# Every engine loop of a 16-head attention kernel written out as a straight program

## The chip, the core and the metric

The kernel runs on one core of one Trainium2 chip. The metric is the device time of one execution in microseconds, as the median of several runs.

## The reference

The input `x` has 1024 tokens of width 128; the context has 6404 rows of width 128. What is computed is, in order:

```python
x = x + L0_xattn(layernorm(x), ctx, ctx)   # 16 heads of 8, 1024 queries on 6404 keys, softmax, output projection
x = x + L0_ffn(layernorm(x))               # 8 experts of rank 16, the best 2 of each token
x = x + L1_xattn(layernorm(x), ctx)        # y = x + causal self attention (16 heads of 64, one shared k and v)
                                           #       + swiglu feed-forward; then 16-head cross attention on ctx
x = x + L1_ffn(layernorm(x))               # feed-forward on weights and activations rounded to a grid
```

Each attention is

```python
sim = jnp.einsum('bhid,bjd->bhij', q, k)
attn = jax.nn.softmax(sim, axis=-1)
out = jnp.einsum('bhij,bjd->bhid', attn, v)
```

## The kernel before

Each engine has a program of its own, and the programs meet only at semaphores; each wait names the count that the semaphore has to reach. The first attention runs in 8 blocks (four heads side by side, half of the queries at a time), each over 51 tiles of 128 keys; the causal attention and the last cross attention run head by head. For each tile of keys TensorE makes scores, ScalarE takes exp of them, and TensorE multiplies the result with v; between these, TensorE makes the next block's or head's scores in the other orientation, and VectorE reduces them to the row maxima which, split in parts, are added to that block's queries as a shift. So the last reductions of a block are followed by a turn on TensorE and copies on ScalarE or VectorE before the next block's scores can start. The sums of probabilities of the last attention are kept by VectorE and GpSimd. Blocks, heads and groups of tiles are loops on every engine; inside them addresses and wait counts are worked out in registers from the loop's index.

Of the kernel before, what the change touches and what calls it, by code (L numbers as in the profile page):

```python
# [31 lines left out]
NT = T // P  # L32
CTX = 6404
KT = -(-CTX // P)
CTXP = KT * P
HALF = 512
H = 16
# [50 lines left out]
def build(nc, a, out):  # L88
    with ExitStack() as ctx:
# [221 lines left out]
        def _(pe):  # L311
# [85 lines left out]
            def block0(b, more):  # L397

                def group(n, first, last):
                    for u in range(3):  # L400
                        kt = 3 * n + u
                        ch = list(CHUNKS0[u]) if more and not last else []
                        for hp in range(2):
                            if not (last and u == 2):
                                scores0(b, kt + 1, hp)
                            elif more:
                                first_scores0(b + 1, hp)
                            for c in ch[0:2] if hp == 0 else ch[2:-1]:
                                max_chunk0(b + 1, n, c)
                        if first and u == 0:  # L410
                            pe.wait_ge(sem("o0_evac"), b + 1)
                            mm(ps_o[:, :], zeros16[:, :], q0[:, 0:HALF], True, False)
                        pv0(b, kt, u, last and u == 2)
                        for c in ch[-1:]:
                            max_chunk0(b + 1, n, c)
                        if last and more and u == 0:
                            shift0(b + 1)

                group(0, True, False)
                if more:  # L420
                    with pe.Fori(1, 16) as n:
                        group(n, False, False)
                else:
                    with pe.Fori(1, 8) as n:
                        group(n, False, False)
                        sums0(n - 1, ps_m[:, ds(((n - 1) % 2) * HALF, HALF)])
                    with pe.Fori(8, 16) as n:
                        group(n, False, False)
                group(16, False, True)

# [20 lines left out]
            pe.wait_ge(sem("k0_pad_others"), G0 - 1)  # L451
            first_scores0(0, 0)
            first_scores0(0, 1)
            with pe.Fori(0, 7) as b:
                block0(b, True)
            block0(7, False)

# [62 lines left out]
            for i in range(8):  # L520
                if i >= 2:
                    pe.wait_ge(sem("ff_done"), i - 1)
                r, hf = i // 2, i % 2
# [108 lines left out]
            pe.wait_ge(sem("s_shifted"), 1)  # L632
            scores_s(0, 0)
            head_s(0, 0, first=True)
            with pe.Fori(0, (H - 4) // 2) as n:
                head_s(2 * n + 1, 1)
                head_s(2 * n + 2, 0)
            head_s(H - 3, 1)
# [61 lines left out]
            def head_c(h, first=False, more=True):  # L700
                for u in range(3):
                    scores1(h, u + 1)
                    if u == 0:
                        if not first:
                            sums_c(h - 1)
                        pe.wait_ge(sem("c_evac"), h + 1)
                    if u == 2 and more and not first:
                        pe.wait_ge(sem("c_recip"), 2 * h)
                    pv1(h, u, u, u == 0, False)

                def group(r, last):
                    for u in range(6):
                        kt = 3 + 6 * r + u
                        ch = list((CHUNKS1_LAST if last else CHUNKS1)[u]) if more else []
                        for c in ch[0:1]:
                            max_chunk1(h + 1, r, c)
                        if not (last and u == 5):
                            scores1(h, kt + 1)
                        for c in ch[1:]:
                            max_chunk1(h + 1, r, c)  # L720
                        pv1(h, kt, u % 3, False, last and u == 5)
                        if last and more and u == 4:
                            shift1("c", h + 1)

                with pe.Fori(0, 7) as r:
                    group(r, False)
                group(7, True)
                if more:
                    pe.wait_ge(sem("c_shifted"), h + 2)
                    scores1(h + 1, 0)  # L730
# [14 lines left out]
            pe.wait_ge(sem("k2_in"), 16)  # L745
            scores1(0, 0)
            head_c(0, first=True)
            with pe.Fori(1, H - 1) as h:
                head_c(h)
            head_c(H - 1, more=False)  # L750
            pe.wait_ge(sem("c_recip"), 2 * (H - 1))
# [6 lines left out]
            for w in range(2):  # L758
                for i in range(6):
                    n = 6 * w + i  # L760
# [13 lines left out]
        def _(dve):  # L774
# [80 lines left out]
                    q = q0[32 * j:32 * j + 32, ds((b // 2) * (4 * T) + (b % 2) * HALF + j * T, HALF)]  # L855
                    dve.tensor_tensor(q, ps_t[32 * j:32 * j + 32, :], q, ALU.add).then_inc(sem("q0_shifted"), 1)

            with dve.Fori(0, 8) as b:
                with dve.Fori(0, 16) as n:
                    unit0(b, n)  # L860
                shift_block0(b)

# [119 lines left out]
            for i in range(28, 2 * H):  # L982
                split_query(i)
            head_s(0, first=True)
            with dve.Fori(1, H - 2) as h:
                head_s(h)
            head_s(H - 2, maxima=False)

# [50 lines left out]
            def head_c(h, odd, first=False, more=True):  # L1039
                dve.wait_ge(sem("p1_exp"), 51 * h + 3)  # L1040
                dve.wait_ge(sem("c_sums"), h + 1)
                dve.tensor_copy(acc_v, probs[:, 0, :]).then_inc(sem("c_add_v"), 1)
                if not first:
                    normalise_c(h - 1, 1 - odd)

                def group(r, last):
                    for u in range(6):
                        if more:
                            for c in (CHUNKS1_LAST if last else CHUNKS1)[u]:
                                reduce1(h + 1, r, c)  # L1050
                            if u == (3 if last else 5):
                                unit1(h + 1, r)
                        if last and more and u == 3:
                            dve.wait_ge(sem("c_turned"), h + 1)
                            parts_c(h + 1)
                        if u % 3 == 0:
                            add_v(h, 1 + 2 * r + u // 3)
                    if last:
                        add_v(h, 17, 2)

                with dve.Fori(0, 7) as r:
                    group(r, False)
                group(7, True)

            with dve.Fori(0, NT) as r:
                for c in range(NCH):
                    reduce1(0, r, c)
                unit1(0, r)
            parts_c(0)
            head_c(0, 0, first=True)  # L1070
            with dve.Fori(0, H // 2 - 1) as n:
                head_c(2 * n + 1, 1)
                head_c(2 * n + 2, 0)
            head_c(H - 1, 1, more=False)
# [56 lines left out]
        def _(act):  # L1131
# [66 lines left out]
            def block0(b, more):  # L1198

                exp0(b, 0, 1)  # L1200
                exp0(b, 0, 2)
                if more:
                    with act.Fori(1, KT // 3) as n:
                        for u in range(3):
                            exp0(b, n, u)
                else:
                    with act.Fori(1, 13) as n:
                        for u in range(3):
                            exp0(b, n, u)
                    sqrt("ln_cx", KT, c_sdev)  # L1210
                    act.preload_act_table(ACT.Exp)
                    with act.Fori(13, KT // 3) as n:
                        for u in range(3):
                            exp0(b, n, u)
                if more:
                    exp0(b + 1, 0, 0)
                act.wait_ge(sem("o0_mm"), 51 * b + 51 + 3)
                act.activation(o0[:, ds(b // 2, 1), ds((b % 2) * HALF, HALF)].rearrange("p a b -> p (a b)"), ps_o[:, :], ACT.Copy)\
                    .then_inc(sem("o0_evac"), 1)

            exp0(0, 0, 0)
            with act.Fori(0, 7) as b:
                block0(b, True)
            block0(7, False)

# [88 lines left out]
                    shift_copies("s", 0)  # L1314
            act.preload_act_table(ACT.Exp)
            exp_s(0, 0)
            with act.Fori(0, H - 1) as h:
                head_s(h)
            head_s(H - 1, more=False)

# [33 lines left out]
            def head_c(h, more=True):  # L1354
                for u in range(3):
                    exp_c(h, 0, u, first=True)
                with act.Fori(1, KT // 3) as n:
                    for u in range(3):
                        exp_c(h, n, u)
                if more:  # L1360
# [4 lines left out]

            act.wait_ge(sem("qc_split"), 2 * H)
            shift_copies("c", 0)
            with act.Fori(0, H - 1) as h:
                head_c(h)
            head_c(H - 1, more=False)  # L1370

# [15 lines left out]
        def _(pool):  # L1387
# [64 lines left out]
                        normalise_s(h - 1, 1 - odd)  # L1452

            head_s(0, 0, first=True)
            with pool.Fori(0, H // 2 - 1) as n:
                head_s(2 * n + 1, 1)
                head_s(2 * n + 2, 0)
            head_s(H - 1, 1)
# [12 lines left out]
                pool.wait_ge(sem("c_add_g"), 33 * h + 2 * n + u - 1 + 2)  # L1471
                pool.tensor_tensor(acc_g, acc_g, probs[:, u, :], ALU.add).then_inc(sem("c_add_g"), 1)  # L1472

            with pool.Fori(0, H) as h:
                pool.wait_ge(sem("p1_exp"), 51 * h + 2 + 3)
                pool.wait_ge(sem("c_sums"), h + 1)
                pool.tensor_tensor(acc_g, probs[:, 1, :], probs[:, 2, :], ALU.add).then_inc(sem("c_add_g"), 2)
                with pool.Fori(1, KT // 3 - 1) as n:
                    add_g(h, n, 1)
                    add_g(h, n, 2)  # L1480
                add_g(h, KT // 3 - 1, 1)
# [100 lines left out]
```

## Time and profile before

| | us |
|---|---|
| median of 3 runs | 4100.78 |
| lowest, highest | 4099.57, 4101.78 |
| span of the profiled execution | 4097.0 |
| TensorE busy | 3839.5 (94%) |
| VectorE busy | 3020.3 (74%) |
| ScalarE busy | 2219.9 (54%) |
| GpSimd busy | 1692.8 (41%) |

The profiled execution ran 70763 instructions, of which the page counts 17876 matmuls, 17876 weight loads, 4889 operations of VectorE, 3571 of ScalarE and 783 of GpSimd; the rest is waits, register operations, branches and the like. The first attention's blocks fill about 220 to 1440 us of the span, the causal attention's heads about 1590 to 1835, the last attention's heads about 1965 to 4045. Matmuls are pipelined and their ends are modelled. "issue" in the chain of waits is time in which the engine waited for nothing that the profile shows.

### The profile page before, as it was taken

The page shows a single profiled execution, that of the slowest core. Times are in us where ns is not written, and L with a number is a line of the kernel's source. Part 1 is how long each engine was busy: PE and PEld are TensorE (multiplying, and loading weights), DVE is VectorE, ACT ScalarE, POOL GpSimd, SP SyncE. Part 2 cuts the span into 40 slices and gives each one's busy share as a digit, 9 for nine tenths or more (in the row PEclk, how much of TensorE's full clock was granted, in tenths as well). Part 3 has the DMA queues.
Part 4 walks back from the last instruction along what each step waited for, and adds up shares of the span by engine and source line. Part 5 has one row for each costly group of instructions (what it writes and reads, how often), then busy time and mean ns, then how long its engine had stood idle before and what let it go on. Part 6 is the DMA issues. An engine that isn't in the chain of part 4 may idle for free.

```text
span 4097.0 us, 70763 instructions
## 1 busy us (share of the span) xinstructions
PE 3839.5 (94%) x17876; PEld 1202.1 (29%) x17876; DVE 3020.3 (74%) x4889; ACT 2219.9 (54%) x3571; POOL 1692.8 (41%) x783
## 2 busy tenths in 40 slices
PE   7999999999999788997999999999999999999993
PEld 3422222222222153433222222222222222222223
DVE  5788888888886536766677777777777777777746
ACT  6566666666667745445444444444444444444451
POOL 2400000000000022773666676666766667666670
PEclk9999999999999989998999999999999999999996
DMA  1010000000000010000000000000000000000000
GB/s 59 0 34 0 0 0 0 0 0 0 0 0 0 0 40 1 0 0 16 0 0 0 0 0 0 0 0 0 0 0 0 0 0 0 0 0 0 0 0 6
DMA packets 7790, 16.13 MB, mean 4 GB/s; under 512 B 994, under 2 KB 4195, under 8 KB 7299
## 3 DMA queue, kind: packets, MB, share of 16 engines
q1 hardware_dynamic: 7746, 15.57, 1.2%
q8 instruction: 25, 0.41, 0.0%
q14 instruction: 19, 0.15, 0.0%
HBM read 15.05 MB, written 0.52 MB: 4 GB/s over the span
## 4 chain that ended last, share of the span: by engine, by line
PE 80%; DVE 10%; issue 6%; ACT 3%; POOL 1%; DVEq 0%; DMA 0%; SPq 0%; ACTq 0%; POOLq 0%
PE ps_s L313 30%; PE ps_o L313 28%; PE ps_m L313 14%; PE ps_t L313 7%; DVE mpart L1013 2%; ACT probs L1196 2%; DVE mpart L843 1%; DVE recip L1034 1%; DVE mrest L833 1%; DVE mx L947 1%; DVE arena_b L939 0%; DVE arena_d L1027 0%; POOL arena_d L1449 0%; DMA arena_c<-in_ctx_t 0%; POOL arena_e L241 0%
## 5 line engine op out<-in xcount | busy, mean ns | idle before, releaser
L1472 POOL TENSOR_TENSOR arena_d<-arena_d,probs 128x1024 f32<-128x1024 f32 x496 | 1316.6, 2654 | 516.4 <-ACT probs L1351 498.7
L1351 ACT ACTIVATE probs<-ps_s 128x1024 f32 (+1 forms) x816 | 835.3, 1024 | 1037.2 <-PE ps_s L313 1037.2
L313 PE MATMUL ps_o<-probs,v_stage 128*9 128x512 f32 (+1 forms) x6528 | 1306.8, 606 | 6.5 <-DVE recip L1034 4.9
L1196 ACT ACTIVATE probs<-ps_s 128x1024 f32<-128x1024 f32 x816 | 831.9, 1020 | 374.9 <-PE ps_o L313 367.7
L1013 DVE TENSOR_REDUCE mpart<-ps_m 128x1 f32<-128x512 f32 (+1 forms) x1152 | 742.4, 657 | 250.0 <-PE ps_m L313 248.5
L843 DVE TENSOR_REDUCE mpart<-ps_m 128x1 f32<-128x512 f32 (+1 forms) x1152 | 718.5, 656 | 137.3 <-PE ps_m L313 136.2
L313 PE MATMUL ps_s<-arena_b,arena_a 128*128 (+1 forms) x1632 | 491.1, 383 | 42.9 <-ACT probs L1196 39.7
L313 PE MATMUL ps_s<-arena_b,arena_c 128*128 (+1 forms) x1632 | 495.4, 386 | 10.7 <-ACT arena_a L1295 8.6
L313 PE MATMUL ps_s<-arena_a,arena_c 128*128 (+1 forms) x1632 | 494.3, 385 | 0.0
L1013 DVE TENSOR_REDUCE mpart<-ps_t 128x1 f32<-128x512 f32 x512 | 351.7, 687 | 150.5 <-PE ps_t L313 150.5
L313 PE MATMUL ps_m<-arena_c,arena_b 128*128 128x512 f16 (+1 forms) x1152 | 427.9, 374 | 22.5 <-DVE mpart L1013 18.2
L1414 POOL MEMSET shift_rows<- 128x512 f16 x1 | 0.5, 524 | 1076.7 <-PE ps_t L313 1076.7
L1027 DVE TENSOR_TENSOR arena_d<-arena_d,probs 128x1024 f32<-128x1024 f32 x272 | 365.2, 1343 | 59.9 <-ACT probs L1351 58.5
L313 PE MATMUL ps_m<-arena_a,arena_b 128*128 (+1 forms) x1152 | 370.5, 374 | 16.3 <-DVE mpart L843 8.4
L843 DVE TENSOR_REDUCE mpart<-ps_t 128x1 f32<-128x512 f32 x512 | 349.3, 682 | 20.3 <-PE ps_t L313 16.6
L313 PEld LDWEIGHTS ps_o<-probs,v_stage 128*9 128x9 f32 (+1 forms) x6528 | 211.3, 111 | 486.4 <-issue 474.0
L313 PEld LDWEIGHTS ps_m<-arena_c,arena_b 128*128 (+1 forms) x1152 | 111.1, 97 | 523.1 <-DVE mpart L1013 356.3
L313 PEld LDWEIGHTS ps_m<-arena_a,arena_b 128*128 (+1 forms) x1152 | 110.8, 97 | 394.6 <-DVE mpart L843 263.4
L313 PEld LDWEIGHTS ps_s<-arena_a,arena_c 128*128 (+1 forms) x1632 | 161.8, 99 | 195.0 <-issue 9.8
L313 PEld LDWEIGHTS ps_s<-arena_b,arena_c 128*128 (+1 forms) x1632 | 153.3, 99 | 193.1 <-issue 108.5
L1344 ACT ACTIVATE v_stage<-arena_a 128x64 f32 (+1 forms) x816 | 202.2, 248 | 0.0
L313 PEld LDWEIGHTS ps_s<-arena_b,arena_a 128*128 (+1 forms) x1632 | 115.1, 97 | 296.3 <-ACT probs L1196 191.5
(227 smaller groups left out, 3113.0 us busy)
## 6 DMA issues: line engine op xcount, KB each, us to landing
arena_c<-in_ctx_t SPq DMA_DIRECT2D x4, 816.0 KB, 8.6
arena_e<-in_wq SPq DMA_DIRECT2D x1, 1024.0 KB
arena_e<-in_wq_s SPq DMA_DIRECT2D x1, 1024.0 KB, 4.7
arena_e<-in_wq_c SPq DMA_DIRECT2D x1, 1024.0 KB, 4.8
arena_c<-in_k_rows SPq DMA_DIRECT2D x1, 816.0 KB, 6.3
arena_d<-in_qw SPq DMA_DIRECT2D x1, 576.0 KB, 4.9
x<-in_x SPq DMA_DIRECT2D x1, 512.0 KB, 4.3
arena_e<-in_wff SPq DMA_DIRECT2D x1, 512.0 KB, 5.5
```

The costliest lines, as they stand in the source:

```text
L313: return pe.matmul(o, l, r, start=start, stop=stop, skip_group_check=True)
L833: ch(dve.scalar_tensor_tensor(out=rest(0), in0=mxv, scalar=-1.0, in1=part(0), op0=ALU.mult, op1=ALU.subtract))
L843: dve.tensor_reduce(mpart[:, c:c + 1], mslot3(c)[:, 0:CW[c]], AX.X, ALU.max).then_inc(sem("m0_red"), 1)
L947: dve.tensor_reduce(mx[:, at:at + 1], mslot(n)[:, 0:w], AX.X, ALU.max).then_inc(sem("sm_red"), 1)
L1013: dve.tensor_reduce(mpart[:, c:c + 1], mslot3(c)[:, 0:CW[c]], AX.X, ALU.max).then_inc(sem("m1_red"), 1)
L1027: dve.tensor_tensor(acc_v, acc_v, probs[:, slot, :], ALU.add).then_inc(sem("c_add_v"), 1)
L1034: dve.reciprocal(recip[:, s], ps_t[:, s]).then_inc(sem("c_recip"), 1)
L1196: act.activation(probs[:, (2 * u + hp) % 3, :], ps_s[:, hp, :], ACT.Exp).then_inc(sem("p0_exp"), 1)
L1344: act.activation(v_stage[:, u, :], v1[:, ds(3 * n + u, 1), :].rearrange("p a b -> p (a b)"), ACT.Copy)\
L1351: act.activation(probs[:, u, :], ps_flat[:, ds(((h + n + u) % 2) * (2 * HALF), 2 * HALF)], ACT.Exp)\
L1414: pool.memset(shift_rows[:, :], 0.0).then_inc(sem("shift_zero"), 1)
L1472: pool.tensor_tensor(acc_g, acc_g, probs[:, u, :], ALU.add).then_inc(sem("c_add_g"), 1)
```

## The change

Every loop on an engine (`Fori`) becomes a loop of the program that builds the kernel, so its body stands in the engine's program once for each pass, and each address and each wait count in it is a constant. The order of the work and the waits stay as they are.

```diff
--- before.py
+++ after.py
@@ -418,13 +418,13 @@
 
                 group(0, True, False)
                 if more:
-                    with pe.Fori(1, 16) as n:
+                    for n in range(1, 16):
                         group(n, False, False)
                 else:
-                    with pe.Fori(1, 8) as n:
+                    for n in range(1, 8):
                         group(n, False, False)
                         sums0(n - 1, ps_m[:, ds(((n - 1) % 2) * HALF, HALF)])
-                    with pe.Fori(8, 16) as n:
+                    for n in range(8, 16):
                         group(n, False, False)
                 group(16, False, True)
 
@@ -451,7 +451,7 @@
             pe.wait_ge(sem("k0_pad_others"), G0 - 1)
             first_scores0(0, 0)
             first_scores0(0, 1)
-            with pe.Fori(0, 7) as b:
+            for b in range(0, 7):
                 block0(b, True)
             block0(7, False)
 
@@ -632,7 +632,7 @@
             pe.wait_ge(sem("s_shifted"), 1)
             scores_s(0, 0)
             head_s(0, 0, first=True)
-            with pe.Fori(0, (H - 4) // 2) as n:
+            for n in range(0, (H - 4) // 2):
                 head_s(2 * n + 1, 1)
                 head_s(2 * n + 2, 0)
             head_s(H - 3, 1)
@@ -722,7 +722,7 @@
                         if last and more and u == 4:
                             shift1("c", h + 1)
 
-                with pe.Fori(0, 7) as r:
+                for r in range(0, 7):
                     group(r, False)
                 group(7, True)
                 if more:
@@ -745,7 +745,7 @@
             pe.wait_ge(sem("k2_in"), 16)
             scores1(0, 0)
             head_c(0, first=True)
-            with pe.Fori(1, H - 1) as h:
+            for h in range(1, H - 1):
                 head_c(h)
             head_c(H - 1, more=False)
             pe.wait_ge(sem("c_recip"), 2 * (H - 1))
@@ -855,8 +855,8 @@
                     q = q0[32 * j:32 * j + 32, ds((b // 2) * (4 * T) + (b % 2) * HALF + j * T, HALF)]
                     dve.tensor_tensor(q, ps_t[32 * j:32 * j + 32, :], q, ALU.add).then_inc(sem("q0_shifted"), 1)
 
-            with dve.Fori(0, 8) as b:
-                with dve.Fori(0, 16) as n:
+            for b in range(0, 8):
+                for n in range(0, 16):
                     unit0(b, n)
                 shift_block0(b)
 
@@ -982,7 +982,7 @@
             for i in range(28, 2 * H):
                 split_query(i)
             head_s(0, first=True)
-            with dve.Fori(1, H - 2) as h:
+            for h in range(1, H - 2):
                 head_s(h)
             head_s(H - 2, maxima=False)
 
@@ -1058,17 +1058,17 @@
                     if last:
                         add_v(h, 17, 2)
 
-                with dve.Fori(0, 7) as r:
+                for r in range(0, 7):
                     group(r, False)
                 group(7, True)
 
-            with dve.Fori(0, NT) as r:
+            for r in range(0, NT):
                 for c in range(NCH):
                     reduce1(0, r, c)
                 unit1(0, r)
             parts_c(0)
             head_c(0, 0, first=True)
-            with dve.Fori(0, H // 2 - 1) as n:
+            for n in range(0, H // 2 - 1):
                 head_c(2 * n + 1, 1)
                 head_c(2 * n + 2, 0)
             head_c(H - 1, 1, more=False)
@@ -1200,16 +1200,16 @@
                 exp0(b, 0, 1)
                 exp0(b, 0, 2)
                 if more:
-                    with act.Fori(1, KT // 3) as n:
+                    for n in range(1, KT // 3):
                         for u in range(3):
                             exp0(b, n, u)
                 else:
-                    with act.Fori(1, 13) as n:
+                    for n in range(1, 13):
                         for u in range(3):
                             exp0(b, n, u)
                     sqrt("ln_cx", KT, c_sdev)
                     act.preload_act_table(ACT.Exp)
-                    with act.Fori(13, KT // 3) as n:
+                    for n in range(13, KT // 3):
                         for u in range(3):
                             exp0(b, n, u)
                 if more:
@@ -1219,7 +1219,7 @@
                     .then_inc(sem("o0_evac"), 1)
 
             exp0(0, 0, 0)
-            with act.Fori(0, 7) as b:
+            for b in range(0, 7):
                 block0(b, True)
             block0(7, False)
 
@@ -1314,7 +1314,7 @@
                     shift_copies("s", 0)
             act.preload_act_table(ACT.Exp)
             exp_s(0, 0)
-            with act.Fori(0, H - 1) as h:
+            for h in range(0, H - 1):
                 head_s(h)
             head_s(H - 1, more=False)
 
@@ -1354,7 +1354,7 @@
             def head_c(h, more=True):
                 for u in range(3):
                     exp_c(h, 0, u, first=True)
-                with act.Fori(1, KT // 3) as n:
+                for n in range(1, KT // 3):
                     for u in range(3):
                         exp_c(h, n, u)
                 if more:
@@ -1365,7 +1365,7 @@
 
             act.wait_ge(sem("qc_split"), 2 * H)
             shift_copies("c", 0)
-            with act.Fori(0, H - 1) as h:
+            for h in range(0, H - 1):
                 head_c(h)
             head_c(H - 1, more=False)
 
@@ -1452,7 +1452,7 @@
                         normalise_s(h - 1, 1 - odd)
 
             head_s(0, 0, first=True)
-            with pool.Fori(0, H // 2 - 1) as n:
+            for n in range(0, H // 2 - 1):
                 head_s(2 * n + 1, 1)
                 head_s(2 * n + 2, 0)
             head_s(H - 1, 1)
@@ -1471,11 +1471,11 @@
                 pool.wait_ge(sem("c_add_g"), 33 * h + 2 * n + u - 1 + 2)
                 pool.tensor_tensor(acc_g, acc_g, probs[:, u, :], ALU.add).then_inc(sem("c_add_g"), 1)
 
-            with pool.Fori(0, H) as h:
+            for h in range(0, H):
                 pool.wait_ge(sem("p1_exp"), 51 * h + 2 + 3)
                 pool.wait_ge(sem("c_sums"), h + 1)
                 pool.tensor_tensor(acc_g, probs[:, 1, :], probs[:, 2, :], ALU.add).then_inc(sem("c_add_g"), 2)
-                with pool.Fori(1, KT // 3 - 1) as n:
+                for n in range(1, KT // 3 - 1):
                     add_g(h, n, 1)
                     add_g(h, n, 2)
                 add_g(h, KT // 3 - 1, 1)
```

## Rows read from the trace of the kernel before

**Rows 1.** Busy time by stretch: PE, PEld, DVE, ACT, POOL, PEclk, DMA share, GB/s

```profile
160.00:220.00 60.00, 56.05 (x183) 25.50 (x181) 44.16 (x78) 34.29 (x61) 24.57 (x22) 0.90 0.00 0
280.00:340.00 60.00, 60.00 (x328) 15.27 (x320) 54.24 (x94) 40.93 (x60) 0.00 (x0) 1.00 0.00 0
...
3100.00:3500.00 400.00, 388.73 (x1634) 114.88 (x1634) 304.27 (x434) 189.63 (x326) 261.47 (x99) 0.99 0.00 0
```

**Rows 2.** Chain of waits between two heads: start, duration, what

```profile
2850.53 0.38 issue
...
2851.74 3.51 PE ps_s L313 x8
2855.25 1.92 PE ps_t L313 x8
...
2873.36 0.86 PE ps_s L313 x4
...
3886.05 3.58 PE ps_s L313 x8
```

**Rows 3.** Page, the larger queue that carries instructions: packets, MB, share

```profile
q8 instruction: 25, 0.41, 0.0%
```

## The prediction

> TensorE bounds the kernel wherever the loops run, and inside a loop no gap is left to remove. In the first attention a stretch of 60 us shows 60.00 us of TensorE, at full granted clock and across several back edges; a long stretch of the last attention is 388.73 of 400 [rows 1]. Register arithmetic and branches therefore hide behind the matmuls there, and taking them out gives nothing.
>
> What is left lies between heads of the last attention. There the next head's shift goes from VectorE over TensorE and ScalarE back to TensorE. The chain of waits has unexplained "issue" time, one piece of 0.38 us, beside ScalarE's copy; after them eight score matmuls take 3.51 us where four take 0.86 elsewhere, so they run at half rate and lose 1.8 us, and the eight sums behind them (1.92 us) somewhat under 1 us more by my estimate [rows 2]. The same slow piece of eight stands at 3886.05, but at only some of the boundaries [rows 2]: TensorE's short idle is at a margin, and an earlier release of 0.1 to 0.4 us may keep the clock up.
>
> The sum: 15 boundaries at about 0.3 us of issue saved are 4 to 5 us; the 15 heads of the self attention, whose chain has such pieces too, give perhaps 2 us; one or two slow pieces fewer give 2 to 3 us. Together 8 us of 4100.8.
>
> Against it stands the reading of instructions: 70,763 executed ones are now each fetched once. Before, straight programs were fetched in a few packets, 25 of them (0.41 MB) on the larger queue [rows 3], and the straight stretch of 160 to 220 us shows TensorE busy 56.05 of 60 us [rows 1], the missing part at a lower clock; I see no stall there. The strongest way to a slower kernel is that ten more boundaries meet the slow piece, at 1.8 us each [rows 2], because the fetches or the shifted releases lengthen TensorE's idle there: about 4,119 us.
>
> I expect 4,092 us, 4,072 to 4,106. Chances: faster by over 0.2% 0.47, within 0.2% 0.39, slower 0.14.

## The result and the profile after

The straight kernel is slower.

| | before | after |
|---|---|---|
| median, us | 4101.28 | 4173.14 |
| lowest, highest, us | 4099.57, 4102.23 | 4168.22, 4174.37 |
| ratio to before, 95% interval | | 1.0174 (1.016 to 1.0189) |
| span of the profiled execution, us | 4097.0 | 4172.6 |

From the page of the kernel after: the instructions, the busy times, the queues that carry instructions (packets, MB, share), and the groups of GpSimd's and VectorE's adds in the last attention (busy, mean ns of one, idle before them).

```profile
span 4172.6 us, 49784 instructions
PE 3865.5 (93%) x17876; PEld 1199.6 (29%) x17876; DVE 3202.4 (77%) x4889; ACT 2219.9 (53%) x3571; POOL 1710.6 (41%) x783
q8 instruction: 145, 2.38, 0.2%
q14 instruction: 98, 0.80, 0.1%
L1472 POOL TENSOR_TENSOR arena_d<-arena_d,probs 128x1024 f32<-128x1024 f32 x496 | 1334.2, 2690 | 574.5 <-ACT probs L1351 557.2
L1027 DVE TENSOR_TENSOR arena_d<-arena_d,probs 128x1024 f32<-128x1024 f32 x272 | 565.2, 2078 | 58.9 <-ACT probs L1351 56.9
```

The same two groups on the page of the kernel before:

```profile
L1472 POOL TENSOR_TENSOR arena_d<-arena_d,probs 128x1024 f32<-128x1024 f32 x496 | 1316.6, 2654 | 516.4 <-ACT probs L1351 498.7
L1027 DVE TENSOR_TENSOR arena_d<-arena_d,probs 128x1024 f32<-128x1024 f32 x272 | 365.2, 1343 | 59.9 <-ACT probs L1351 58.5
```

Every engine executes the same operations, 21,000 register operations and branches are gone, and yet VectorE is busy for 182 us more: its 272 adds take 2078 ns on average where they took 1343. On the chain of waits that ended last, VectorE's share rose from 10% to 23% (before, then after):

```profile
PE 80%; DVE 10%; issue 6%; ACT 3%; POOL 1%; DVEq 0%; DMA 0%; SPq 0%; ACTq 0%; POOLq 0%
```

```profile
PE 66%; DVE 23%; ACT 6%; issue 4%; POOL 1%; DMA 0%; SPq 0%; ACTq 0%; DVEq 0%; POOLq 0%
```

Who waited for whom on TensorE says the same: its matmuls for the maxima wait for VectorE 58.9 us in place of 18.2 (kernel before first, then after; total, times, longest).

```profile
PE ps_m L313 <- DVE mpart L1013: 18.2, 43, 0.7
```

```profile
PE ps_m L313 <- DVE mpart L1013: 58.9, 136, 2.2
```

The stretches that answer to [rows 1] are slower in both attentions (the same columns; the kernel after is somewhat behind in its work there); in the last one 1590 matmuls were done in 400 us, where it was 1634:

```profile
160.00:220.00 60.00, 56.92 (x187) 26.18 (x186) 45.34 (x81) 35.67 (x66) 24.75 (x22) 0.89 0.00 0
280.00:340.00 60.00, 58.99 (x321) 14.85 (x321) 52.84 (x91) 39.33 (x59) 0.00 (x0) 1.00 0.00 1
3100.00:3500.00 400.00, 384.16 (x1590) 111.91 (x1588) 329.38 (x419) 184.72 (x317) 259.83 (x97) 0.99 0.00 1
```

At the boundary between two heads the piece that answers to [rows 2] became what the prediction hoped for: eight scores in 1.90 us where it was 3.51, and eight sums in 1.89 where it was 1.92 (chain of waits of the kernel after).

```profile
2901.87 0.05 issue
2901.92 1.90 PE ps_s L313 x8
2903.82 1.89 PE ps_t L313 x8
```

But the slow piece had not gone. It came about 12 us earlier, at a wait of TensorE for VectorE's maxima (chain, timeline, and a stretch with the granted clock 0.50, which is 1.2 GHz):

```profile
2885.23 3.02 DVE arena_d L1027
```

```profile
2888.91 0.39 PE L313 MATMUL ps_m<-arena_c,arena_b 128*128 128x512 f16 x1 [2.17 <-DVE mpart L1013]
```

```profile
2889.80:2893.20 3.40, 3.40 (x11) 0.88 (x7) 1.54 (x3) 0.20 (x1) 0.66 (x1) 0.50 0.03 7
```

In the kernel before it fell on the next head's scores:

```profile
2851.90:2855.30 3.40, 3.40 (x10) 1.10 (x11) 0.27 (x1) 1.53 (x4) 0.00 (x0) 0.50 0.00 0
```

Such a stretch of 3.4 us at half the granted clock stands at nine of the 15 boundaries of the kernel before and at 14 of 15 in the kernel after.

Where the 75.6 us between the two profiled executions lie, from the starts of TensorE's output products in the two traces. A head of the last attention is three tiles of keys and then eight passes of six tiles (one expectation below calls a pass a group; otherwise a group is three tiles):

| stretch, us | before | after |
|---|---|---|
| first attention, first to last output product | 1212.8 | 1238.2 |
| one of its blocks | 153.4 | 156.6 |
| last attention, first to last output product | 2036.2 | 2091.2 |
| one pass of six tiles, passes 2 to 7 of a head | 14.57 | 14.94 |
| first pass of a head; last pass | 15.38; 18.62 to 20.03 | 14.94; 19.78 to 21.42 |
| all else | 848.0 | 843.2 |

So two losses, 25.4 and 55.0 us, and 4.8 us gained elsewhere. Of the 55.0 us, passes 2 to 7 of 15 heads make 33, the last passes 28, and the first ones give back 6.

**First attention: which of two waits stands on the instruction.** Before its exp ScalarE waits for the scores (`s0_mm`) and for earlier output products (`o0_mm`). In the records each exp carries one of the two waits, and an instruction ahead of it the other. In the kernel before, 771 of the 816 exps carry the late wait, with a register operation holding the early one; the other 45, most of them in the last block, have it the other way round. In the kernel after all 816 have it so. So the waits stayed as they were in the program's text, but not on the instructions that carry them. These are the instruction records of ScalarE in the two traces (start us, duration ns); TensorE's last output product ended at 443.077 and at 443.795 us:

```
before  441.920    35  ALU_OP           L1195  waits for s0_mm
        443.144  1023  ACTIVATE (exp)   L1196  waits for o0_mm
after   443.861    17  EVENT_SEMAPHORE  L1195  waits for o0_mm
        443.922  1024  ACTIVATE (exp)   L1196  waits for s0_mm
```

The first instruction that waits for TensorE starts 67 and 66 ns behind the drawn end of the product; in the kernel after, the exp comes 61 ns behind it. Each tile of keys has this turn once: 51 times 61 ns are 3.1 us a block, 25 us in all eight, and a block grew by 3.2.

**Last attention: who starts first.** The adds of the kernel before, GpSimd's and then VectorE's (timeline; GpSimd's line merges two adds, the first of 3.31 us):

```profile
2794.42 5.74 POOL L1472 TENSOR_TENSOR arena_d<-arena_d,probs 128x1024 f32<-128x1024 f32 x2 [1.98 <-ACT probs L1351]
```

```profile
2793.71 0.68 DVE L1013 TENSOR_REDUCE mpart<-ps_t 128x1 f32<-128x512 f32 x1
2794.31 1.22 DVE L1027 TENSOR_TENSOR arena_d<-arena_d,probs 128x1024 f32<-128x1024 f32 x1
2795.44 1.28 DVE L1013 TENSOR_REDUCE mpart<-ps_m 128x1 f32<-128x512 f32 x2
```

and of the kernel after:

```profile
2810.11 2.35 POOL L1472 TENSOR_TENSOR arena_d<-arena_d,probs 128x1024 f32<-128x1024 f32 x1 [1.47 <-ACT probs L1351]
```

```profile
2809.83 0.68 DVE L1013 TENSOR_REDUCE mpart<-ps_t 128x1 f32<-128x512 f32 x1
2810.43 3.11 DVE L1027 TENSOR_TENSOR arena_d<-arena_d,probs 128x1024 f32<-128x1024 f32 x1
2813.47 1.27 DVE L1013 TENSOR_REDUCE mpart<-ps_m 128x1 f32<-128x512 f32 x2
```

Before, VectorE starts 0.11 us ahead of GpSimd and takes 1.22 us. After, GpSimd starts 0.32 us ahead, and VectorE's add takes 3.11 us: it ends 1.08 us behind the end of GpSimd's (2810.11 + 2.35 = 2812.46), and 1.08 is 0.14 less than the 1.22 that it takes alone. This is so in every second group of three tiles (106 of the 272 adds), and the maxima behind it reach TensorE late. Two things moved the start: ScalarE's exp now waits for the scores itself and ends 0.28 us earlier against VectorE's reductions (0.40 us ahead of VectorE's add where it was 0.12), and GpSimd starts 0.077 us behind the exp's end, where it needed 0.231 when a register operation held the wait and another followed it. The Trainium skill, page "SBUF — State Buffer", section "Who interferes with whom", says that a VectorE instruction with two SBUF inputs and a GpSimd instruction that reads SBUF exclude each other, and that whichever starts first blocks the other for its whole length; the trace agrees, with 1215 and 3114 ns for the same add.

### The profile page after: what moved, and what is told of

Read it like the earlier page. It is cut to its first block, busy times and chain, and to the rows that moved or that the text cites. A ratio compares the mean times of both kernels' runs of the same rounds, so it can differ in the third digit from the quotient of the medians.

```text
span 4172.6 us, 49784 instructions
## 1 busy us (share of the span) xinstructions
PE 3865.5 (93%) x17876; PEld 1199.6 (29%) x17876; DVE 3202.4 (77%) x4889; ACT 2219.9 (53%) x3571; POOL 1710.6 (41%) x783
## 3 DMA queue, kind: packets, MB, share of 16 engines
q8 instruction: 145, 2.38, 0.2%
## 4 chain that ended last, share of the span: by engine, by line
PE 66%; DVE 23%; ACT 6%; issue 4%; POOL 1%; DMA 0%; SPq 0%; ACTq 0%; DVEq 0%; POOLq 0%
PE ps_s L313 25%; PE ps_o L313 23%; PE ps_m L313 11%; DVE arena_d L1027 9%; DVE mpart L1013 6%; PE ps_t L313 6%; ACT probs L1196 5%; DVE mpart L843 2%; DVE recip L1034 1%; DVE recip L959 1%; DVE mx L947 1%; DVE arena_e L241 1%; DVE shift_rows L832 1%; DVE arena_b L939 0%; DMA arena_c<-in_ctx_t 0%
## 5 line engine op out<-in xcount | busy, mean ns | idle before, releaser
L1351 ACT ACTIVATE probs<-ps_s 128x1024 f32<-128x1024 f32 x816 | 836.5, 1025 | 1092.1 <-PE ps_s L313 1092.1
L1196 ACT ACTIVATE probs<-ps_s 128x1024 f32<-128x1024 f32 x816 | 832.6, 1020 | 399.5 <-PE ps_o L313 393.5
L1027 DVE TENSOR_TENSOR arena_d<-arena_d,probs 128x1024 f32<-128x1024 f32 x272 | 565.2, 2078 | 58.9 <-ACT probs L1351 56.9
L313 PE MATMUL ps_s<-arena_b,arena_a 128*128 128x512 f16 x1632 | 490.4, 383 | 61.4 <-ACT probs L1196 47.0
L313 PE MATMUL ps_s<-arena_b,arena_c 128*128 128x512 f16 x1632 | 493.6, 384 | 5.8 <-ACT arena_a L1295 4.4
L313 PE MATMUL ps_s<-arena_a,arena_c 128*128 128x512 f16 x1632 | 491.2, 383 | 0.0
L313 PE MATMUL ps_m<-arena_c,arena_b 128*128 128x512 f16 (+1 forms) x1152 | 432.4, 378 | 62.8 <-DVE mpart L1013 58.9
L313 PE MATMUL ps_m<-arena_a,arena_b 128*128 128x512 f16 (+1 forms) x1152 | 375.9, 377 | 13.6 <-DVE mpart L843 6.4
L313 PEld LDWEIGHTS ps_s<-arena_a,arena_c 128*128 128x128 f16 x1632 | 161.2, 99 | 197.5 <-issue 8.5
L313 PEld LDWEIGHTS ps_s<-arena_b,arena_a 128*128 128x128 f16 x1632 | 122.2, 98 | 320.8 <-ACT probs L1196 270.6
L313 PEld LDWEIGHTS ps_s<-arena_b,arena_c 128*128 128x128 f16 x1632 | 152.1, 99 | 183.3 <-issue 69.7
L1344 ACT ACTIVATE v_stage<-arena_a 128x64 f32<-128x64 f32 x816 | 202.3, 248 | 0.0
```

The lines of the kernel that those rows point to most:

```text
L313: return pe.matmul(o, l, r, start=start, stop=stop, skip_group_check=True)
L1027: dve.tensor_tensor(acc_v, acc_v, probs[:, slot, :], ALU.add).then_inc(sem("c_add_v"), 1)
L1196: act.activation(probs[:, (2 * u + hp) % 3, :], ps_s[:, hp, :], ACT.Exp).then_inc(sem("p0_exp"), 1)
L1344: act.activation(v_stage[:, u, :], v1[:, ds(3 * n + u, 1), :].rearrange("p a b -> p (a b)"), ACT.Copy)\
L1351: act.activation(probs[:, u, :], ps_flat[:, ds(((h + n + u) % 2) * (2 * HALF), 2 * HALF)], ACT.Exp)\
```

## The experiments

Six kernels; each ratio is to the kernel before, measured beside it (4099.7 and 4099.6 us). Main theory: the two causes above. Strongest rival: the straight programs have to be read from memory (243 packets in place of 44) and that, or their length on TensorE, costs the time.

### The late wait back on ScalarE's exp

The straight kernel, but in the first attention:

```diff
-                    act.wait_ge(sem("s0_mm"), 2 * i + hp + 1)
                     act.wait_ge(sem("o0_mm"), i + 2 + hp)
+                    act.wait_ge(sem("s0_mm"), 2 * i + hp + 1)
```

> The straight kernel with one thing changed: in the first attention ScalarE names its wait for TensorE's output matmuls (o0_mm) before its wait for the scores (s0_mm) instead of behind it, so that the late one of the two stands on the exp itself and the early one in a wait instruction of its own. Theory (a late wait in an instruction of its own costs ScalarE 0.06 us before the exp): the seven blocks go back from 156.56 to 153.4 us and the last one from 142.4 to 139.5, together 25 us, so about 4148 us (1.0115 of the kernel before). Rival (the straight programs are read from memory 243 packets instead of 44, and that slows the engines): every instruction is still read once, so 4173 us and blocks of 156.6 us.

Measured: 4145.98 us (4140.08 to 4149.70), 1.0107 of the kernel before (1.0091 to 1.0124), 27 us below the straight kernel. Blocks are 153.2 us, the last one 140.6, six tiles of the last attention 14.94 as in the straight kernel. All instructions are still read once. The same 300 us of the first attention, 620 to 920, hold these counts of matmuls in the kernel before, the straight one, and this one:

```profile
620.00:920.00 300.00, 296.61 (x1617) 74.98 (x1609) 259.78 (x456) 206.36 (x302) 0.00 (x0) 1.00 0.00 0
```

```profile
620.00:920.00 300.00, 292.03 (x1582) 73.26 (x1583) 256.92 (x446) 201.94 (x296) 0.00 (x0) 1.00 0.00 1
```

```profile
620.00:920.00 300.00, 295.98 (x1616) 74.86 (x1616) 261.96 (x456) 206.50 (x303) 0.00 (x0) 1.00 0.00 1
```

The first cause is shown: two waits in the other order give back what the first attention had lost, but for about 1 us in the last block.

### VectorE's add first

The straight kernel with one wait more on GpSimd:

```diff
             def add_g(h, n, u):
+                if u == 1 and n <= 16:
+                    pool.wait_ge(sem("c_add_v"), 18 * h + n + 3)
                 pool.wait_ge(sem("p1_exp"), 51 * h + 3 * n + u + 3)
```

> The straight kernel with one wait added: in the last attention GpSimd's first add of each group of three tiles waits until VectorE's add of the same group is done. Nothing else changes. Theory (GpSimd's add, when it starts first, holds VectorE's add for 1.9 us, and VectorE's late row maxima hold TensorE): all adds of VectorE in the steady groups take 1.22 us again instead of 3.11 in every second group, six tiles take 14.57 us instead of 14.94, and the stage gives back the 51 us it lost, so about 4122 us (1.005), although a wait was added. Rival (reading of instructions, or the straight programs of TensorE and ScalarE themselves): no gain, 4173 us or more.

Measured: 4073.74 us (4072.78 to 4075.32), 0.9937 (0.9921 to 0.9954): 99 us below the straight kernel, and 26 us below the kernel before, more than the theory had. GpSimd's and VectorE's adds, from its page:

```profile
L1474 POOL TENSOR_TENSOR arena_d<-arena_d,probs 128x1024 f32<-128x1024 f32 x496 | 1178.0, 2375 | 682.9 <-DVE arena_d L1027 647.0
L1027 DVE TENSOR_TENSOR arena_d<-arena_d,probs 128x1024 f32<-128x1024 f32 x272 | 377.3, 1387 | 62.3 <-ACT probs L1351 60.3
```

The mean of VectorE's adds (1387 ns) is no lower than in the kernel before (1343), since another add now pays: the last one of each head starts behind GpSimd's and takes 3.40 us, on the way to the sums. The first add of a head, some 2.63 us at 14 of 16 heads of the kernel before, takes 1.22.

Six tiles take 14.57 us in every pass from the first on, and the last pass of a head takes 17.2 us, where the kernel before needed 18.62 to 20.03. No stretch at half the granted clock is left at the 15 boundaries. The last attention is 1992.1 us long (2036.2 before, 2091.2 straight). The first attention keeps its 1238.2 us. The second cause is shown; and the kernel before had a part of the same cost in its first and last passes, which the theory had not counted.

### GpSimd alone straight

The kernel before, all loops kept, but in the last attention:

```diff
-            with pool.Fori(0, H) as h:
+            for h in range(0, H):
...
-                with pool.Fori(1, KT // 3 - 1) as n:
+                for n in range(1, KT // 3 - 1):
```

> The kernel before with only GpSimd's loops of the last attention written out; all others stay loops. Before, GpSimd's add starts 0.231 us behind the end of the exp that releases it, and VectorE's add in the contested group starts 0.117 us behind it; written out, GpSimd should start 0.077 us behind it and so 0.04 us ahead of VectorE. Theory: the order of the two adds turns in every second group and the kernel gets slower by up to 50 us, 4130 to 4152 us; since the margin is only 0.04 us, an unchanged 4101 us would say that GpSimd's earlier start alone is not enough and that ScalarE's is needed too. Rival (reading of instructions, which comes from TensorE's and ScalarE's long programs): 4101 us.

Measured: 4193.15 us (4191.68 to 4196.20), 1.0229 (1.0212 to 1.0246): slower than the whole change. Its timeline, GpSimd and then VectorE:

```profile
2806.00 2.35 POOL L1472 TENSOR_TENSOR arena_d<-arena_d,probs 128x1024 f32<-128x1024 f32 x1 [1.76 <-ACT probs L1351]
```

```profile
2806.04 3.39 DVE L1027 TENSOR_TENSOR arena_d<-arena_d,probs 128x1024 f32<-128x1024 f32 x1
```

GpSimd is 0.04 us ahead, as expected, and that is enough: VectorE's add takes 3.39 us and ends 1.08 us behind GpSimd's. Six tiles take 15.22 us, and the last attention 2129.5, 93 us more than in the kernel before. The size was expected too small, mainly since the less GpSimd is ahead, the longer VectorE is blocked: 3.39 us at 0.04, 3.27 at 0.17, 3.11 at 0.32. Only 7 instruction packets more than before were read (51 in place of 44), so the reading of instructions has no part in this loss.

### ScalarE alone straight

The kernel before, all loops kept, but in the last attention:

```diff
-                with act.Fori(1, KT // 3) as n:
+                for n in range(1, KT // 3):
...
-            with act.Fori(0, H - 1) as h:
+            for h in range(0, H - 1):
```

> The kernel before with only ScalarE's loops of the last attention written out. The register work that stands between the arrival of TensorE's scores and the exp goes away, so the exp should end 0.28 us earlier against VectorE's reductions, and with it GpSimd's add, which then starts about 0.05 to 0.17 us ahead of VectorE's. Theory: GpSimd goes first in every second group, VectorE's adds there take 3.1 us, and the kernel gets slower by 40 to 50 us, 4140 to 4152 us, although ScalarE itself is quicker. Rival (shorter reaction times can only help; the loss comes from reading instructions or from TensorE's program): 4095 to 4101 us.

Measured: 4164.91 us (4158.65 to 4166.60), 1.0154 (1.0137 to 1.0171). GpSimd and VectorE:

```profile
2796.65 2.36 POOL L1472 TENSOR_TENSOR arena_d<-arena_d,probs 128x1024 f32<-128x1024 f32 x1 [1.69 <-ACT probs L1351]
```

```profile
2796.82 3.27 DVE L1027 TENSOR_TENSOR arena_d<-arena_d,probs 128x1024 f32<-128x1024 f32 x1
```

GpSimd is 0.17 us ahead, six tiles take 15.1 us, the last attention 2102.0. An exp that only comes earlier is enough to turn the order. The loss of 65 us is above the 40 to 50 expected, in part for the same reason: VectorE is held for longer than the 3.1 us that was expected.

### Both edits in the straight kernel

> The straight kernel with both edits: ScalarE's late wait stands on the exp itself, and GpSimd's first add of each group waits for VectorE's. If the two causes are separate (one in the first attention, one in the last), their gains add: 4073.7 less about 26 us, so 4048 us (0.987 of the kernel before), with blocks of 153.2 us and six tiles of the last attention in 14.57 us. If they share a cause, the sum falls short of that by 10 us or more.

Measured: 4049.39 us (4047.35 to 4050.62), 0.9874 (0.9858 to 0.9891), 1.4 us above the 4048 expected; the two measured gains, 27.2 and 99.4 us, would give 4046.6. The first attention is 1213.0 us long, the last 1992.1. The two causes are separate, and curing both gives back more than the whole loss.

### The added wait in the kernel with loops

> The kernel before, all loops kept, with only the added wait of GpSimd's first add for VectorE's. It says what the straight form is worth once the order of the adds is no longer left to chance. Theory: the first group of a head loses its 15.38 us (14.57 us), which is 12 us over 15 heads, and the last group is quicker too, 1 to 3 us a head, so 4055 to 4080 us; the straight kernel with both edits should still be ahead by 5 to 20 us, because its reactions between heads are shorter. Rival (the straight form is worth nothing in itself): both kernels within 4 us of each other. Other rival (the straight form alone brought the gain of 26 us over the kernel before that the straight kernel with the added wait shows): about 4100 us here.

Measured: 4062.22 us (4060.46 to 4067.59), 0.9905 (0.9888 to 0.9921). Its last attention is 1995.1 us long, first passes 14.57 to 14.71 and last passes about 17.3 us, and no boundary has a stretch at half the granted clock. So the straight form with both edits is 13 us ahead of the loops with the same order of the adds. In the last attention that is 3 us; the rest lies in the stages between and around the two attentions. In part it may not be the straight form's: the profiled execution of the loops was the slowest of its four (4067.6 us) and had a granted clock of 0.58 over 1500 to 1545 us, where the kernel before, with the same program there, had 0.85 (the two in this order):

```profile
1500.00:1545.00 45.00, 39.80 (x153) 32.29 (x154) 14.48 (x58) 11.96 (x21) 2.06 (x2) 0.58 0.08 28
```

```profile
1500.00:1545.00 45.00, 38.95 (x202) 28.42 (x203) 17.06 (x62) 13.45 (x24) 2.27 (x3) 0.85 0.08 28
```

How the 13 us divide stays open.

What the wait gains over the kernel before shows in the first pass of a head (14.6 to 14.7 us where it was 15.38) and in the chain between heads. Before, the second of VectorE's small operations on the maxima takes 2.19 us (start, duration):

```profile
2846.63 0.18 DVE L832 TENSOR_SCALAR shift_rows<-mx 128x8 f16<-128x8 f32 x1
2846.85 2.19 DVE L833 SCALAR_TENSOR_TENSOR mrest<-mx,shift_rows 128x8 f32<-128x8 f32 x1
```

With loops and the added wait it takes 0.17:

```profile
2823.72 0.18 DVE L832 TENSOR_SCALAR shift_rows<-mx 128x8 f16<-128x8 f32 x1
2823.94 0.17 DVE L833 SCALAR_TENSOR_TENSOR mrest<-mx,shift_rows 128x8 f32<-128x8 f32 x1
```

An operation on 8 elements a row had stood behind an add of GpSimd (2846.59 to 2848.98 us), on the path that releases the next head.

## Why the prediction was wrong

The main cause of the loss is the order in which two adds start. In the last attention of the straight kernel, GpSimd's add starts 0.32 us ahead of VectorE's instead of 0.11 us behind it, VectorE's add then takes 3.11 us instead of 1.22 in every second group of three tiles, and the stage is 55.0 us longer (2036.2 to 2091.2). The two engines' adds don't run beside each other, and the later one pays. With one wait added that puts VectorE's add first, the straight kernel fell from 4173.1 to 4073.7 us. The second cause is 25 us in the first attention: with constants, ScalarE's late wait stood in an instruction of its own, 61 ns ahead of the exp, once per tile. With the two waits named in the other order, and nothing else changed, the straight kernel took 4146.0 us. With both edits it took 4049.4, below the 4099.6 of the kernel with loops.

Point by point:

- The step that failed: the prediction said that inside the loops no gap was left to remove, and taking register work out would change nothing there. It was read from TensorE's busy time, 60.00 of 60 us and 388.73 of 400. A full TensorE says that it can't get faster, not that it can't get slower. And its busy time can hide short gaps: a score matmul is drawn 379 ns long while the next one starts 213 to 216 ns later. In 300 us of the first attention the busy time fell by 4.6 us (296.61 to 292.03), and the matmuls done by 35 of 1617, which is 6.5 us. The missing slack was to be read elsewhere on the page of before (ScalarE's exps of the first attention; TensorE's weight loads for the scores; each with its idle time and what ended it):

```profile
L1196 ACT ACTIVATE probs<-ps_s 128x1024 f32<-128x1024 f32 x816 | 831.9, 1020 | 374.9 <-PE ps_o L313 367.7
L313 PEld LDWEIGHTS ps_s<-arena_b,arena_a 128*128 (+1 forms) x1632 | 115.1, 97 | 296.3 <-ACT probs L1196 191.5
```

  The exps wait 367.7 us for TensorE's output products, and the weight loads 191.5 us for those exps. That is a closed circle, and it had no slack: 61 ns more in it made each block of 51 tiles 3.2 us longer.
- The register operations were treated as pure cost. They were also delays, of 0.154 us on GpSimd and 0.28 us on ScalarE, and these held up an order of VectorE's and GpSimd's adds that was right by 0.11 us. Taking away either delay alone turned it: with GpSimd's loops of the last attention alone written out the kernel took 4193.2 us, with ScalarE's alone 4164.9.
- That the straight form shortens the way between heads (forecast: 0.3 us at each of 15, and one or two slow pieces fewer) held for the boundary itself. From the turn of the shift to the sums it was 4.1 us at six boundaries of the kernel before and 5.3 to 5.5 at nine, and 3.54 us at all 15 after. The slow piece had cost the eight scores 1.6 us (3.51 to 1.90) and the eight sums almost nothing (1.92 to 1.89), where 1.8 and nearly 1 were forecast. But VectorE came late to these boundaries, and the last six tiles of a head, which hold this way, still got 1.3 to 2.8 us longer at 14 of the 15.
- The self attention gained 1.5 us (231.0 to 229.5 us from its first to its last output product), where about 2 were forecast.
- That reading the instructions costs no time that shows held, though there were 49,784 of them and not 70,763, which is the kernel before with its register operations and branches. They came in 243 packets in place of 44, and the straight kernel with both edits, which reads as many, is the fastest of all. The Trainium skill, page "Runtime: NRT & Kernel Launch", section "Instruction fetch mechanics", says that straight code streams in blocks of 16 KiB ahead of its execution; the trace agrees on the size on the larger queue, with 2.38 MB in 145 packets, 16.4 KB each; on the smaller one they are 8.2 KB (0.80 MB in 98). That they came ahead of execution no run shows directly.
- The way to a slower kernel that the prediction named was ten more slow pieces between heads, from longer idle time of TensorE there: 4,119 us. It happened in a small part, and from another cause. TensorE's granted clock fell to one half (1.2 GHz) for 3.4 us at nine of the 15 boundaries before, so only six were left to fall, and at 14 after, 10 to 11 us ahead of the shift's turn, where TensorE waited 2.16 us for VectorE's late maxima. The 15th had the same wait and no such stretch, and was 1.63 us shorter; before, two boundaries alike but for it differ by 1.35 us. So I estimate 14 times 1.63 less 9 times 1.35, about 11 us of the 55. With VectorE's add put first no such stretch was left.
- The way that did most was in the page before: 272 adds of VectorE with a mean of 1343 ns, where 242 of them took 1215, and 496 of GpSimd with a mean of 2654, where an undisturbed one takes 2350. Both means said that the two already met, and so that a shift of a few hundred ns could decide who pays.

## What to carry to other kernels

Where two engines exclude each other, find out who starts first and by how much; if the margin is a few hundred ns, any change of reaction times can turn it, and a wait that fixes the order (here 26 to 37 us gained over the kernel with loops, by a wait added) can be worth more than faster reactions (the straight form with both edits was 13 us ahead of the loops with the added wait). Where an instruction needs two waits, look at which of them ends up on the instruction itself and let it be the one that comes last. An engine that is busy 98% of the time bounds what can be gained, not what can be lost: before a change of reaction times, list the circles through it that have no slack.

## What the runs showed of the hardware

- Two operations with inputs in SBUF, 128 x 1024 in float32, on VectorE (1215 ns alone) and GpSimd (2350 ns alone) don't run beside each other: the later one ends 1.08 us (VectorE) or 2.21 us (GpSimd) behind the end of the earlier one, about 0.14 us less than it takes alone, so it took up to 3.41 us on VectorE and 3.42 us on GpSimd. A lead of 0.04 us decided in every steady pass, and once one of 0.01 us did. Even operations on 8 elements a row took 2.19 us (two inputs, 0.17 alone) and 1.95 us (one input, float32 to float16, 0.18 alone) behind GpSimd's add.
- A wait in an instruction of its own, as the last to be met, cost ScalarE 61 ns before the next instruction. ScalarE's first reaction came 66 to 67 ns behind the drawn end of an output product and 35 to 36 ns behind that of a score matmul (these ends are modelled); GpSimd's add started 77 ns behind the end of the exp it waited for, and 231 ns with two register operations ahead of it, the first of which held the wait.
- TensorE's granted clock fell to one half for 3.4 us at 14 of 15 places where it had idled 2.16 us, and not at the 15th; the stretch cost 1.63 us there.
- Loops cost TensorE nothing that could be seen where it is fed: six tiles of the last attention, one pass of its loop, took 14.57 us with loops and written out.
